# A two-layer interaction tower: the first group of samples in halves, Gram blocks on 64-row tiles, first-layer chunks spread over a group

## The diff under test

Five things change together.

1. The first group is looked up, written, read and multiplied in two halves of 16 samples, through a scratch tensor of its own; the four even shifted loads of the first half are issued by ScalarE's queue. TensorE starts the second layer after the first half. The second half's pair products stand among VectorE's work in tiles 0 and 1, and its chunks on TensorE in tile 1.
2. Gram blocks use 64 rows (four samples) and 160 columns, two for each tile, on the upper and the lower half of the array. The four tiles of a group are done in one visit, after bank 0 of tile 1 of the next group; the outputs take four places of the ring, which now has 6 banks (`gm` is gone).
3. The chunks of the next group's first layer, which stood in tiles 0 to 2, stand in tiles 0 to 3; the first comes after bank 6 of tile 0 and not after bank 4.
4. VectorE's sum of a group's first layer moves from tile 3 of the group before to tile 0 of the group itself, behind bank 3 and the second half of the reduction. `cur_lo` is made after bank 3 of tile 3.
5. The second filter's layout in memory, its split into parts, and the place where weights of the top network are loaded change; group 2 is gathered as a whole before GpSimd's first pair products; VectorE copies one of the last two Gram blocks.

```diff
-RING = 5
+RING = 6
...
-LAYER1_AT = {(0, 4): 0, (0, 9): 1, (1, 3): 2, (1, 7): 3, (2, 1): 4, (2, 4): 5, (2, 8): 6}
+LAYER1_AT = {(0, 6): 0, (0, 9): 1, (1, 6): 2, (2, 3): 3, (2, 8): 4, (3, 1): 5, (3, 4): 6}
 E_TURN_AT = (0, 2)
-FIRST_LAYER1_AT = {(1, 6): 0, (1, 9): 1, (2, 2): 2, (2, 5): 3, (2, 8): 4, (3, 0): 5, (3, 2): 6}
-FIRST_E_TURN_AT = (1, 0)
-GRAM_LAG = 2
-GRAM_AFTER = 0
-GRAM_COPY = 1
+FIRST_LAYER1_AT = {(2, 6): 0, (2, 8): 1, (3, 0): 2, (3, 2): 3, (3, 3): 4, (3, 5): 5, (3, 6): 6}
+FIRST_E_TURN_AT = (2, 4)
+SECOND_HALF_AT = {(1, 2): range(0, 3), (1, 3): range(3, 5), (1, 4): range(5, NC1)}
+SECOND_HALF_PAIRS_AT = {(0, 2): range(0, 2), (0, 3): range(2, 4), (1, 0): range(4, NC1)}
+GRAM_AT = (1, 0)
+LAST_GRAM_AT = (3, 0)
...
 # SyncE
-            write_rows(0)
-            load_fields(0)
+            write_first(0)
+            load_first_fields(0)
+            for c in range(1, NC1, 2):
+                load_first(sp, 0, c)
+            write_first(1)
+            load_first_fields(1)
             for c in range(NC1):
-                load_shifted(0, c)
-            load_block(0)
+                load_first(sp, 1, c)
...
 # GpSimd
-            for q in range(LQ):
-                gather(0, q)
+            for h in range(FIRST):
+                for q in range(FIRST_Q):
+                    gather_first(h, q)
...
 # ScalarE
-                    if b == GRAM_COPY and n >= GRAM_LAG:
-                        copy_gram(n - GRAM_LAG)
+                    if r == 0:
+                        for group, batch in batches_after(i, q, b - 1):
+                            for h in range(RT):
+                                copy_gram(group * BATCHES + batch, h)
...
 # VectorE
-                    if r == 0 and q == GT - 1 and 0 < i < NG - 1:
-                        split_lo(i + 1)
+                    if i == 0:
+                        for c in SECOND_HALF_PAIRS_AT.get((q, r), ()):
+                            make_first_pairs(1, c)
+                    if n == 1 and r == 2:
+                        split_first_lo(1)
+                        sum_first_cur1(1)
                     if r < HALVES and n > 0:
                         reduce_products(n - 1, r)
-                    if r == 2 and q == GT - 1 and i + 1 < NG:
-                        if i == 0:
-                            split_lo(1)
-                        sum_cur1(i + 1)
+                    if r == 1 and q == GT - 1 and 0 < i < NG - 1 or r == 2 and q == GT - 1 and i == 0:
+                        split_lo(i + 1)
+                    if r == 1 and q == 0 and i > 0:
+                        sum_cur1(i)
...
 # TensorE
             def layer1(group, c):
                 wait_pairs(pe, group, c)
                 if c == 0:
-                    wait(pe, lo_made, group)
-                    wait(pe, z1_made, group)
+                    pe.wait_ge(lo_made, of_group(group - 1))
+                    pe.wait_ge(z1_made, of_group(group - 1))
...
-            def gram_tile(n):
...
-                nc.tensor.matmul(gm[:, 0:TB * FG], cur2[:, n % 2, :],
-                                 e_block[:, i % 2, q, :, :].rearrange("p b f -> p (b f)"),
-                                 start=True, stop=True).then_inc(gram_done, 1)
+            def make_grams(batch):
+                i, k = divmod(batch, BATCHES)
+                pe.wait_ge(cur2_made, HALVES * RT * (batch + 1))
+                pe.wait_ge(block_in[i % 2], 16 * TB * (i // 2 + 1))
+                for h in range(RT):
+                    bank_is_free(PLACE["gram", batch, h])
+                for t in range(RT):
+                    n = batch * RT + t
+                    for h in range(RT):
+                        at = slice(h * KT, (h + 1) * KT)
+                        nc.tensor.matmul(ring(PLACE["gram", batch, h])[:, t * SB * FG:(t + 1) * SB * FG],
+                                         cur2[at, n % CUR2, :],
+                                         e_block[at, i % 2, n % GT, :, :].rearrange("p b f -> p (b f)"),
+                                         start=True, stop=True).then_inc(gram_done, 1)
```

More of the change, by code:

```diff
@@ L39 @@
 LOOKED = 3
-EARLY = 5
 TURN = -(-(NC1 * JC) // LK)
 EXT = F + TURN * LK
+FIRST = 2
+FIRST_B = GB // FIRST
+FIRST_K = P // FIRST_B
+FIRST_Q = -(-F // FIRST_K)
+FIRST_REM = F - (FIRST_Q - 1) * FIRST_K
+FIRST_TURN = -(-(NC1 * JC) // FIRST_K)
+FIRST_T = GT // FIRST
+FIRST_ROW = ROW // FIRST
+assert FIRST * FIRST_Q == LQ and F + FIRST_TURN * FIRST_K == EXT
 ACT_BANKS = (1, 2, 4, 5, 7, 8)
@@ L76, in fields, with batches_after, ring_order @@
     return range(b * FB, min(F, (b + 1) * FB))
+def batches_after(i, q, b):
+    found = []
+    if i > 0 and (q, b) == GRAM_AT:
+        found = [(i - 1, k) for k in range(BATCHES)]
+    if i == NG - 1 and (q, b) == LAST_GRAM_AT:
+        found = [(i, 0)]
+    return found
+def ring_order():
+    for n in range(NT):
+        for b in range(NB):
+            yield "layer2", n, b
+            for i, k in batches_after(n // GT, n % GT, b):
+                for h in range(RT):
+                    yield "gram", i * BATCHES + k, h
+    for h in range(RT):
+        yield "gram", NG * BATCHES - 1, h
+IN_RING = list(ring_order())
+PLACE = {x: k for k, x in enumerate(IN_RING)}
+TAIL = len(IN_RING)
 DVE_PER_TILE = sum(len(fields(b)) for b in DVE_BANKS)
@@ L149, in cin_tower, with ring @@
         l1 = ps("l1")
-        gm = ps("gm")
+        def ring(k):
+            return l2[k % RING]
         ids_in = sem("ids_in")
@@ L161, in cin_tower @@
         idx_made = sem("idx_made")
+        first_gathered = [sem(f"first_gathered_{h}") for h in range(FIRST)]
+        first_written = [sem(f"first_written_{h}") for h in range(FIRST)]
+        first_a_in = sem("first_a_in")
+        first_b_in = [sem(f"first_b_in_{c}") for c in range(NC1)]
         gathered = [sem(f"gathered_{r}") for r in range(LOOKED)]
@@ L204, in wait, with of_group, layer1_through, fillings @@
                 eng.wait_ge(s, value)
+        def of_group(group):
+            return group + 2
+        def layer1_through(group, c):
+            return (group + 1) * NC1 + c + 1
+        def fillings(group):
+            return group // LOOKED + (1 if group % LOOKED else 0)
         def wait_pairs(eng, group, c):
             if group == 0:
-                eng.wait_ge(first_pairs, c + 1)
+                eng.wait_ge(first_pairs, NC1 + c + 1)
             else:
                 eng.wait_ge(pairs_made, (group - 1) * NC1 + c + 1)
[L213 to L218, removed]
+        def grams_through(batch):
+            return (batch + 1) * RT * RT
+        def gram_copy(copy, batch, h):
+            at = batch * RT * TB
+            return copy(gram[:, :, at:at + RT * TB].rearrange("p f (t b) -> p f t b", b=TB)[:, :, :, h * SB:(h + 1) * SB],
+                        ring(PLACE["gram", batch, h])[:, 0:RT * SB * FG].rearrange("p (t b f) -> p f t b", t=RT, f=FG))
+        def half(h):
+            return slice(h * FIRST_ROW, (h + 1) * FIRST_ROW)
+        def load_first(eng, h, c):
+            at = scratch_first.offset + (h * EXT + c * JC) * FIRST_ROW
+            eng.dma_start(rows[0:KC, 2 + c, half(h)],
+                          bass.AP(scratch_first.tensor, at, [[FIRST_ROW, F], [FIRST_ROW, JC], [1, FIRST_ROW]])
+                          ).then_inc((first_b_in[c], b_in[c])[h], 16)
         @block.sync
@@ L222, in _, with write_first, load_first_fields @@
             sp.dma_start(raw_ids[:, :, :], ids).then_inc(ids_in, 16)
-            sp.dma_start(base[:, :], bases).then_inc(ids_in, 16)
-            for h, cols in enumerate(W1_HALVES):
-                sp.dma_start(w1_raw[:, cols], f1[:, cols]).then_inc(w1_in[h], 16)
+            for h, part in enumerate(W1_HALVES):
+                sp.dma_start(w1_raw.rearrange("p (c n) -> p c n", n=W1_FIELDS * M)[:, part, :],
+                             f1.rearrange("c p n -> p c n")[:, part, :]).then_inc(w1_in[h], 16)
+            def write_first(h):
+                sp.wait_ge(first_gathered[h], 16 * FIRST_Q)
+                at = scratch_first.offset + h * EXT * FIRST_ROW
+                full, q = FIRST_Q - 1, h * FIRST_Q
+                sp.dma_start(bass.AP(scratch_first.tensor, at, [[D, P], [FIRST_K * FIRST_ROW, full], [1, D]]),
+                             looked[:, 0, q:q + full, :]).then_inc(first_written[h], 16)
+                sp.dma_start(bass.AP(scratch_first.tensor, at + F * FIRST_ROW,
+                                     [[D, P], [FIRST_K * FIRST_ROW, FIRST_TURN], [1, D]]),
+                             looked[:, 0, q:q + FIRST_TURN, :]).then_inc(first_written[h], 16)
+                sp.dma_start(bass.AP(scratch_first.tensor, at + full * FIRST_K * FIRST_ROW,
+                                     [[D, FIRST_REM * FIRST_B], [1, D]]),
+                             looked[0:FIRST_REM * FIRST_B, 0, q + full, :]).then_inc(first_written[h], 16)
+            def load_first_fields(h):
+                sp.wait_ge(first_written[h], 16 * 3)
```

(191 more changed lines are left out.)

111 lines of the change are left out of this document (60 added, 51 removed).

## The program it belongs to

```python
e = jnp.stack([tbl_0[ids[:, 0]], ..., tbl_38[ids[:, 38]]], axis=1)   # (512, 39, 16)
x0 = xk = e
for W in (f0, f1, f2):
    z = jnp.einsum('bfd,bgd->bfgd', x0, xk).reshape(b, f * g, d)
    xk = jnp.einsum('bpd,pm->bmd', z, W)                              # (512, 128, 16)
    outs.append(xk)
z = jnp.sum(jnp.concatenate(outs, axis=1), axis=-1)
h = jnp.concatenate([z, dense_ctx], axis=1)
h = jnp.maximum(h @ W_top1 + b_top1, 0.0)
h = jnp.maximum(h @ W_top2 + b_top2, 0.0)
y = h @ W_top3
```

## The kernel as it stood

| what | before |
|---|---|
| time, median of 3 runs | 665.04 us (664.97 to 665.35) |
| the profiled execution, and its span in the trace | 664.59 us, 662.7 us |
| granted TensorE clock | 1.0 of full speed in all slices |
| busy: TensorE, VectorE, ScalarE, GpSimd | 632.6, 556.9, 516.2, 303.8 us |
| busy from 140 to 300 us (160 us): TensorE, VectorE, ScalarE | 159.50, 145.11, 135.23 us |
| one first-layer chunk (two passes) in the chain of waits | 0.86 us |
| one Gram block (two passes) in the chain of waits | 0.54 us, one for each tile |
| the sum over the 16 numbers of a group's first layer on VectorE (L466) | 679 ns, 16 of them |
| first and last bank of the second layer | from 38.16 us, to 608.7 us |

### Its profile

One profiled execution on the slowest core, in us unless ns is written; L12 is line 12 of the kernel. 1 busy time (PEld: TensorE's weight loads), 2 busy tenths in 40 slices (PEclk: granted clock), 3 DMA queues, 4 the chain that ended last, 5 costly groups with the idle time before them and its releaser, 6 DMA issues.

```text
span 662.7 us, 9261 instructions
## 1 busy us (share of the span) xinstructions
PE 632.6 (95%) x2531; PEld 462.7 (70%) x2531; DVE 556.9 (84%) x1175; ACT 516.2 (78%) x1682; POOL 303.8 (46%) x277
## 2 busy tenths in 40 slices
PE   0599999999999999999999999999999999999998
PEld 0467777777777777777777777777777777776673
DVE  2478988889897979898898989797989889899780
ACT  3066878888888888887888888888888787889582
POOL 5765758574637263727455473726362320001400
PEclk9999999999999999999999999999999999999999
DMA  6651422323213232322222221323232210401000
GB/s 222 166 139 17 119 57 80 86 56 74 62 50 81 50 79 42 78 54 66 55 66 69 58 62 50 78 54 79 42 78 53 63 30 6 159 0 33 0 1 0
DMA packets 67625, 43.39 MB, mean 65 GB/s; under 512 B 48491, under 2 KB 51563, under 8 KB 67190
## 3 DMA queue, kind: packets, MB, share of 16 engines
q1 hardware_dynamic: 61218, 39.82, 22.1%
q0 software_dynamic: 5120, 1.29, 2.2%
q10 hardware_dynamic: 1236, 1.70, 0.8%
HBM read 39.44 MB, written 2.07 MB: 63 GB/s over the span
## 4 chain that ended last, share of the span: by engine, by line
PE 72%; DVE 21%; issue 2%; DMA 2%; POOL 1%; SPq 1%; DVEq 0%; ACT 0%
PE l L584 16%; PE l L585 15%; PE l L586 15%; PE l L538 14%; DVE cur L476 10%; DVE acc L504 6%; PE gm L547 3%; PE l L599 2%; DVE cur_lo L462 2%; DVE prod L504 1%; POOL looked L313 1%; DVE acc L501 1%; PE gm L623 1%; PE gm L620 1%; PE gm L621 1%
## 5 line engine op out<-in xcount | busy, mean ns | idle before, releaser
L398 ACT ACTIVATE prod<-l,e_tile 128x128 f32<-128x128 f32 x1536 | 460.8, 507 | 93.7 <-PE l L586 79.7
L584 PE MATMUL l<-w_lo,cur_hi 128*128 128x512 f32 (+1 forms) x640 | 304.4, 476 | 4.3 <-issue 1.4
L585 PE MATMUL l<-w_hi,cur_lo 128*128 128x512 f32 (+1 forms) x640 | 247.8, 387 | 0.0
L586 PE MATMUL l<-w_hi,cur_hi 128*128 128x512 f32 (+1 forms) x640 | 246.8, 386 | 0.0
L504 DVE SCALAR_TENSOR_TENSOR acc<-l,e_tile,acc 128x128 f32<-128x128 f32 x704 | 202.4, 342 | 49.6 <-PE l L586 47.5
L476 DVE TENSOR_REDUCE cur<-prod 128x64 f32<-128x1664 f32 x128 | 239.9, 1875 | 0.1
L217 POOL TENSOR_TENSOR rows<-rows 117x512 f32<-117x512 f32 x105 | 135.3, 1299 | 201.4 <-DMA rows<-scratch 200.4
L313 POOL DMA_INDIRECT looked<-table,idx x160 | 156.6, 978 | 38.6 <-issue 33.4
L584 PEld LDWEIGHTS l<-w_lo,cur_hi 128*128 128x128 f32 x640 | 120.2, 188 | 64.9 <-DVE acc L504 22.7
L585 PEld LDWEIGHTS l<-w_hi,cur_lo 128*128 128x128 f32 x640 | 120.6, 188 | 44.7 <-issue 25.3
L586 PEld LDWEIGHTS l<-w_hi,cur_hi 128*128 128x128 f32 x640 | 120.2, 188 | 24.1
(11 more groups left out here) (49 smaller groups left out, 191.9 us busy)
## 6 DMA issues: line engine op xcount, KB each, us to landing
rows<-scratch SPq DMA_DIRECT2D x128, 234.0 KB
looked<-table,idx POOLq DMA_INDIRECT x160, 2.4
rows<-f SPq DMA_DIRECT2D x1, 2496.0 KB, 9.4
e_block<-e_tile SPq DMA_DIRECT2D x128, 9.8 KB
gram<-f SPq DMA_DIRECT2D x1, 1280.0 KB, 9.8
gram<-f SPq DMA_DIRECT2D x1, 1216.0 KB, 12.5
scratch<-looked SPq DMA_DIRECT2D x16, 72.0 KB, 2.2
wt<-w_top ACTq DMA_DIRECT2D x1, 768.0 KB, 4.7
```

Of the source, the lines that this page charges most:

```text
L398: last = nc.scalar.activation(prod[:, par, :, r * FB + j], l2[k % RING][:, j * M:(j + 1) * M], ACT.Copy, scale=e_tile[:, i % 2, q, f:f + 1])
L584: nc.tensor.matmul(out, hi, w1_lo[:, cols], start=True, stop=False)
L585: nc.tensor.matmul(out, lo, w1_hi[:, cols], start=False, stop=False)
L586: nc.tensor.matmul(out, hi, w1_hi[:, cols], start=False, stop=True).then_inc(layer2_bank, 1)
```

## Measured

The edit cost 2.0% of the run time.

The changed kernel takes 677.78 us (median of 6 runs, 677.03 to 679.79) against 665.19 us: 1.0195 times the kernel before, 95% interval 1.0179 to 1.0211, so 12.6 us slower. The profiled execution took 679.79 us, span 678.0 us.

The account below looks back on a forecast made before the run. The prediction took TensorE as the limit between 38 and 609 us, with VectorE having about 10% to spare. It summed 665 - 11 (start) + 1 (given back) + 18 (14 longer groups) = 673 us, range 650 to 684 us.

Parts of the forecast that it names:

- The start gains 11 us, 1 us goes back: Start: fewer gathers and half the bytes bring the second layer to 26 to 28 us; group 0 returns about 1 us.
- Gram blocks give 0.7 us a group: TensorE's Gram blocks, 2.2 us a group: two half-array blocks side by side take half; with weight loads, 0.7 us less.
- The sum is ready 6.8 to 7.3 us after bank 0's last matmul starts; TensorE is there after 4.8 us and waits 2 to 2.5 us: First chunk after bank 6 of tile 0: TensorE waits 2 to 2.5 us for VectorE's sum in each of 14 groups.
- Nothing in the group gives it back: Within a group: the 2 to 2.5 us wait is not recovered elsewhere, since TensorE was the limit.
- A group grows by 1.3 us, 18 us in all: Net of the new wait and the Gram gain, a group grows by 1.3 us or so: 18 us in 14 groups.
- The strongest way to the other side: VectorE reaches the sum earlier, TensorE loses no wait; start and Gram blocks alone give about 645 us; chance of faster 0.29.

## Review

### Why the prediction was right

It said slower, 673 us, and the kernel took 677.8 us, because a new wait would cost more than the start and the Gram blocks give. That is what happened.

The main cause: the change lets TensorE's first chunk of the next group wait for a small sum on VectorE (0.68 us of work) which it puts behind 5.66 us of other work in the same tile. TensorE was the limit, and it stands still for 2.42 us in each of 14 groups, 33.9 us in all. With the sum put ahead of the reduction and nothing else altered, the changed kernel took 639.7 us instead of 677.8 us, and with VectorE untouched and the chunks three banks later 649.7 us. The kernel before, with this order alone, took 718.3 us instead of 665.4 us; 9 drops of TensorE's clock behind the waits, at 1.6 us each, make an estimated 14 us of that.

Point by point:

1. *The start gains 11 us, 1 us goes back.* Right. The second layer starts at 27.45 us, not 38.16 us (forecast 26 to 28), and 0.7 us is given back in the first group. The parts are not the forecast's, and that their sum came out is partly luck: it counted 6.25 us for five gathers fewer and left nearly 5 us to the loads, chunks and splits; these gave 2.7 us, and 1.8 us came from a first gather that leaves earlier, as the row numbers no longer wait for a second transfer.
2. *Gram blocks give 0.7 us a group.* The mechanism was right: the visit takes 1.50 us from bank to bank, where the four Gram blocks of the kernel before took 0.56 us each where nothing else was waited for, 2.2 us in a group. The 16 passes of 160 columns on half arrays take 1.36 us, 85 ns each; passes half as long as the 320-column ones, one behind the other, would take as long as before. The Trainium skill, TensorEngine Tiling (Array Packing), Key Properties, says that tiles of the array can load weights and multiply in parallel; the trace agrees, 85 ns against some 135 ns for half of a 320-column pass, and the two passes of a pair start 7 ns apart and the pairs 136 ns. Without the wait a group takes 34.83 us, 1.1 us less than the 35.96 us of before; 0.7 us of that is the Gram visit. The other 0.4 us the forecast didn't have. In the kernel before, the first Gram block of a group costs 0.92 us, as TensorE's weight load for bank 1 waits there for VectorE to read a ring bank:
```profile
326.39 0.19 PEld L584 LDWEIGHTS l<-w_lo,cur_hi 128*128 128x128 f32 x1 [0.60 <-DVE acc L504]
```
The changed kernel doesn't show that wait. The sum's move isn't what took it away: in the kernel before with the new order of the sum and the first chunk, the block still costs 0.90 to 0.94 us. Between the sixth ring bank, the visit and the other moves no run decides.
3. *The sum is ready 6.8 to 7.3 us after bank 0's last matmul starts; TensorE is there after 4.8 us and waits 2 to 2.5 us.* Right, term by term: 7.2 us, 4.95 us, and a wait of 2.42 to 2.43 us in all 14 groups.
4. *Nothing in the group gives it back.* Right. A group is 2.65 us shorter with the wait taken out, and no other wait appeared; with 1.80 us of it taken out, 0.62 us was left.
5. *A group grows by 1.3 us, 18 us in all.* Too small by 3 us. 1.3 us is the low end of the forecast's own terms, 2 to 2.5 us less 0.7 us; their middle is 1.55 us. Measured, a group takes 37.48 us, 1.52 us more than before. That this lies so near the middle is luck: each wait costs 2.65 us and not 2.25 us, but the Gram blocks and the ring give 1.1 us and not 0.7 us. A wait costs more than its idle time of 2.42 us, since in the dense stream a matmul starts 0.16 us before the profile's end of the one ahead of it (0.39 us long, 0.23 us apart), which is lost at a wait, and the chunk behind the wait takes 0.07 us longer. The clock was left out: two drops to its lower level in the profiled execution, 1.6 and 1.5 us.

By the spans, from the kernel before at 662.7 us: start and first group -10.0; Gram blocks and ring -14.7 (13 groups of 34.83 us instead of 35.96 us); idle time at the waits +33.9; what each wait costs beyond it +3.2 (14 times 0.23 us); clock +3.1; together +15.5, and 678.0 - 662.7 = 15.3 us was measured. Without the misplaced sum the change is a gain of 3.9%.

The strongest way to the other side, VectorE reaching the sum earlier, would have ended near 645 us by the forecast; when VectorE was made to do just that, the time was 639.7 us, as a group gains 1.1 us and not 0.7 us.

### What to carry to other kernels

Where engines run fixed programs and hand results to each other, count for each hand-over both sides from one common event: how long until the producer reaches it in its own program order, how long until the consumer asks. A producer with 10% to spare still stalls the engine that limits, if a short result that is asked for early stands behind long work that nobody asks for yet; here moving it ahead cost nothing (VectorE is busy for 556.4 us with the sum ahead, 557.7 us with it behind).

A large change can hide a gain behind one misplaced line, here 25 us (665.4 to 639.7 us): read the table of waits for the one that is new, and move its two ends one at a time.

### What the runs showed of the hardware beyond the forecast

TensorE's granted clock fell from 2.4 GHz to 1.2 GHz behind gaps of only 2.4 to 2.7 us, between stretches in which it was busy all the time, but not behind all of them: behind 2 of 14 equal gaps of 2.42 us in the profiled execution of the changed kernel, and behind 9 of 13 gaps of 2.63 to 2.69 us, but not behind one of 1.64 us, when the order alone was put into the kernel before. A drop cost 1.5 to 1.8 us. With gaps of 0.5 to 0.6 us the clock was 1.0 throughout. Why some gaps of 2.42 us brought it down and others did not is open.
